# A rebuilt prologue: keys and values computed among the first attention steps, in a cross-attention and mixture-of-experts kernel

## The edit

Each of Wk, Wq and Wv/Wo gets high and low halves of its own, and the raw weights are loaded straight to where the low half will stand, in halves of 512 columns, each with its own semaphore. Keys K0, K1 and K2 stay in the prologue; K3 to K7 and all V go between events of the first steps (`EARLY`), and the splits with them. The zeros of the key blocks are written two pairs at a time, those of the values by VectorE. S waits only for its own keys. The warm-up matmuls go from 16 to 4 and 4. The tails of the values are split in events of their own (VH, VL). The order of the events of a step (`STEP`) is another, and each engine, GpSimd too now, has its own table of shifts. The statistics of the slot embeddings (SA) are cut into five events. PV waits for its own T and the tail's. `b_pick` and `b_row` (the biases of the experts as a matmul) have 128 rows instead of 48.

```diff
-WARM = 16
+WK, WV, WQ, WO = range(4)
+LOW_DVE = ((WK, 0), (WK, 1), (WQ, 0))
 PROLOGUE = [
-    ('K', 0), ('split', 1), ('zeros',), ('K', 2), ('K', 1), ('K', 3), ('K', 4), ('K', 5), ('LN', 0), ('XN', 0),
-    ('K', 6), ('K', 7), ('split', 2), ('V', 0, 0, 0), ('xT', 0, 0), ('V', 0, 0, 1), ('xT', 0, 1), ('V', 0, 1, 1),
-    ('V', 0, 1, 0), ('mask',), ('Q', 0, 0), ('Q', 0, 1), ('V', 1, 0, 0), ('V', 1, 0, 1), ('V', 1, 1, 1),
-    ('V', 1, 1, 0), ('split', 3),
+    ("cT", 0), ("zeros", 0), ("warm", 4), ("zeros", 1), ("split", WK, 0), ("LN", 0), ("cT", 1), ("bk",),
+    ("split", WQ, 0), ("K", 0), ("XN", 0), ("warm", 4), ("K", 1), ("xT", 0, 0), ("xT", 0, 1), ("mask",),
+    ("split", WK, 1), ("Q", 0, 0), ("K", 2), ("zeros", 3), ("split", WV, 0),
 ]
+EARLY = {
+    ("Q", 1, 0): [("K", 4)],
+    ("R", 0, 1): [("split", WQ, 1), ("K", 6), ("cT4",), ("V", 0, 0, 0), ("K", 7), ("V", 0, 0, 1), ("split", WV, 1)],
+    ("LN", 1): [("VH", 0, 0), ("VL", 0, 0)],
+    ("Q", 2, 1): [("VH", 0, 1), ("V", 1, 0, 0), ("VL", 0, 1)],
+    ("S", 1, 1, 1): [("V", 1, 0, 1)],
+    ("R", 1, 1): [("VH", 1, 0), ("VL", 1, 0), ("V", 1, 1, 0), ("V", 1, 1, 1), ("V", 0, 1, 0)],
+    ("S", 2, 0, 1): [("VH", 1, 1), ("VL", 1, 1)],
+    ("S", 3, 1, 0): [("split", WO, 0)],
+    ("S", 0, 0, 1): [("zeros", 2), ("K", 5)],
+    ("S", 4, 0, 0): [("split", WO, 1)],
+    ("Q", 2, 0): [("V", 0, 1, 1)],
+    ("XN", 1): [("XB", 0)],
+    ("Q", 1, 1): [("K", 3)],
+    ("S", 0, 0, 0): [("Q", 0, 1)],
+}
-STEP = "R1 LN S00 S01 PV0 T0 Q0 R0 PV1 XN Q1 S10 T1 T2 Y0 Y1 S11 xT0 xT1"
-LATER_DVE = {'R': 3.5, 'T': 0.5, 'SB': 2, 'SA': 2, 'PV': 1, 'XN': -1}
-LATER_ACT = {'S': 3.5, 'Q': 0.5, 'seT': -1, 'T': 0.5}
-N2_AT = 20
+STEP = "R1 S00 S01 PV0 T0 LN R0 PV1 Q0 XN S10 Q1 T2 S11 T1 xT0 Y0 xT1 Y1"
+LATER_DVE = {
+    "R": 3.5, "T": 0.5, "SB": 2, "SA": 2, "PV": 1, "XN": -1, ("K", 2): -1, ("Q", 0, 0): -2, ("VL", 0, 0): 3,
+    ("K", 5): 1, ("VH", 0, 0): 3, ("K", 1): -3, ("K", 4): -1, "xT1": -1, ("VL", 1, 1): -3, "S10": -2,
+    ("split", WO, 1): -1,
+}
+LATER_ACT = {
+    "S": 3.5, "Q": 0.5, "seT": -1, "T": 0.5, "PV0": -1, ("K", 1): -3, "S10": 4.5, "S01": 4.5, "T1": -0.5,
+    ("V", 0, 0, 0): -1, "Y0": -3, ("cT", 0): 2, ("XB", 0): 1, "LN": -1, ("Q", 0, 1): 2, "xT0": -1,
+    ("XN", 0): -2, ("VL", 0, 0): -2, "T0": -1.5, "xT1": -2,
+}
+LATER_POOL = {
+    "R1": 1, "SA": -0.5, "S10": -1, "T1": 5, "Q0": 1, "SB": -2, ("zeros", 0): -3, "PV1": 3, "Q1": 1, "XN": -3,
+    "xT1": -0.5, "T0": 2, "Y1": -2,
+}
+N2_AT = 19
...
+def part(ev):
+    return {"S": lambda: f"S{ev[2]}{ev[3]}", "T": lambda: f"T{ev[2]}", "Q": lambda: f"Q{ev[2]}",
+            "PV": lambda: f"PV{ev[2]}", "R": lambda: f"R{ev[2]}", "Y": lambda: f"Y{ev[2]}",
+            "xT": lambda: f"xT{ev[2]}"}.get(ev[0], lambda: ev[0])()
...
-    at = [i + by.get(ev, by.get(ev[0], 0)) for i, ev in enumerate(order)]
+    at = [i + by.get(ev, by.get(part(ev), by.get(ev[0], 0))) for i, ev in enumerate(order)]
...
-    attention = attention_schedule(GROUPS, QUADS)
+    attention = []
+    for ev in attention_schedule(GROUPS, QUADS):
+        attention += EARLY.get(ev, []) + [ev]
...
-    norms = [("SA",)] + [("SB", t) for t in range(ST)]
+    norms = [("SA", k) for k in range(ST // 2 + 1)] + [("SB", t) for t in range(ST)]
...
+    def weight_halves(stack, name, shape):
+        high = sb(stack, name + "_high", shape, F32R)
+        at = -(-nc.sbuf_base // 32) * 32
+        low = sb(stack, name + "_low", shape, F32R)
+        return [high, low, nc.alloc_sbuf_tensor_at(name + "_raw", shape, F32, offset=at)]
...
-    wkq = halves(top, "wkq", [P, KD, DM])
+    wkq = weight_halves(top, "wkq", [P, KD, DM])
-    wvo = halves(att, "wvo", [P, 2 * DM])
+    wvo = weight_halves(att, "wvo", [P, 2 * DM])
-    wraw = sb(pro, "wraw", [P, 2, 2 * DM])
+    wk = weight_halves(pro, "wk", [P, KD, DM])
-    b_pick = small("b_pick", 0, 0, [32 + E, E, P], F32R)
-    b_row = small("b_row", 1, 0, [32 + E, BW], F32R)
+    b_pick = small("b_pick", 0, 0, [P, E, P], F32R)
+    b_row = small("b_row", 1, 0, [P, BW], F32R)
...
-        load_weights(0)
+        load_half(WK, 0)
         sp.dma_start(bk_c[:], bk.rearrange("(m p) -> p m", p=P)).then_inc(d_bk, 16)
         sp.dma_start(x1[:, 0:2], x_t[:, 0:2]).then_inc(d_x, 16)
-        load_weights(1)
-        load_weights(2)
+        load_half(WQ, 0)
...
+        load_half(WK, 1)
         sp.dma_start(mask_u8[:], mask.rearrange("a b (t p) k -> p (a b t) k", p=P)).then_inc(d_mask, 16)
+        load_half(WV, 0)
+        load_half(WQ, 1)
+        load_half(WV, 1)
...
+        wait_done(sp, LAST_V)
+        sp.dma_start(wo[2], Wo.rearrange("(k p) n -> p k n", p=P)).then_inc(d_w[WO][0], 16)
...
-                if s_i == 0:
-                    wait_used(pe, ("K", PAIRS - 1))
-                    pe.wait_ge(zeros_ready, 1)
+                if n < QUADS and j == 0:
+                    wait_used(pe, ("K", p))
+                    pe.wait_ge(zeros_ready, n + 1)
...
-                pe.wait_ge(t_high, t_no[("T", n, 2)] + 1)
+                both = max(t_no["T", n, pp], t_no["T", n, 2]) + 1
+                pe.wait_ge(t_high, both)
                 if n == 0:
                     pe.wait_ge(v_low, 2 * B)
+                    pe.wait_ge(vm_zeros, 2)
+                    wait_used(pe, LAST_V)
```

More of the change, by code:

```diff
@@ L76, in attention_schedule, with in_order @@
     return order
+def part(ev):
+    return {"S": lambda: f"S{ev[2]}{ev[3]}", "T": lambda: f"T{ev[2]}", "Q": lambda: f"Q{ev[2]}",
+            "PV": lambda: f"PV{ev[2]}", "R": lambda: f"R{ev[2]}", "Y": lambda: f"Y{ev[2]}",
+            "xT": lambda: f"xT{ev[2]}"}.get(ev[0], lambda: ev[0])()
 def later(order, by):
-    at = [i + by.get(ev, by.get(ev[0], 0)) for i, ev in enumerate(order)]
+    at = [i + by.get(ev, by.get(part(ev), by.get(ev[0], 0))) for i, ev in enumerate(order)]
     return [order[i] for i in sorted(range(len(order)), key=lambda i: (at[i], i))]
+def in_order(order, *numbers):
+    for no in numbers:
+        kept = [no[ev] for ev in order if ev in no]
+        assert kept == sorted(kept), "an engine's events leave the order of the counts that it raises"
 def program(nc, io):
@@ L113, in program @@
     assert D == 2 * P and DM == 1024 and ES == 1024 and F == 512 and B == 2 and T4 <= P
-    prologue = [("cT", k) for k in range(KD)] + [("warm", WARM)] + PROLOGUE
-    assert {ev for ev in PROLOGUE if ev[0] in "KV"} == {("K", p) for p in range(PAIRS)} | {
-        ("V", b, c, t) for b in range(B) for c in range(2) for t in range(2)}
-    attention = attention_schedule(GROUPS, QUADS)
+    prologue = list(PROLOGUE)
+    attention = []
+    for ev in attention_schedule(GROUPS, QUADS):
+        attention += EARLY.get(ev, []) + [ev]
     last_q, last_y = attention.index(("Q", GROUPS * QUADS - 1, 1)), attention.index(("Y", GROUPS - 1, 0))
@@ L131, in program @@
     attention = head + tail + attention[last_y:]
-    attention_dve = later(attention, LATER_DVE)
-    attention_act = later(attention, LATER_ACT)
+    before_ffn = prologue + attention
+    order_dve, order_act, order_pool = (later(before_ffn, by) for by in (LATER_DVE, LATER_ACT, LATER_POOL))
+    first = [ev for ev in prologue + attention if ev[0] in ("K", "V")]
+    assert sorted(first) == sorted([("K", p) for p in range(PAIRS)] + [
+        ("V", b, c, t) for b in range(B) for c in range(2) for t in range(2)])
+    LAST_K, LAST_V = [[ev for ev in first if ev[0] == kind][-1] for kind in ("K", "V")]
     logits = []
@@ L174, in program @@
         if ev[0] == "V":
-            v_no[ev] = len(v_no)
-            if ev[3] == 1:
-                tail_no[ev] = len(tail_no)
+            (tail_no if ev[3] else v_no)[ev] = len(tail_no if ev[3] else v_no)
         if ev[0] in ("cT", "K", "xT", "Q", "PV", "seT", "x2T", "sT", "HT"):
             high_no[ev] = len(high_no)
+    r_no = {ev: i for i, ev in enumerate(ev for ev in before_ffn if ev[0] == "R")}
+    in_order(order_dve, acc_no, s_no, t_no, r_no)
+    in_order(order_act, high_no, s_no, t_no, v_no)
+    in_order(order_pool, r_no)
+    in_order(later(logits + slots, LATER_SLOTS_DVE), acc_no)
+    in_order(later(experts, LATER_EXPERTS_DVE) + combine, acc_no)
     top = ExitStack()
@@ L319, in acc @@
         return ps[:, NS + NT + no % NA, :]
[L322 to L325, removed]
+    d_ctx, d_bk, d_x, d_x_rest, d_small, d_bo, d_mask, d_gain, d_se = (sem(s) for s in (
+        "d_ctx", "d_bk", "d_x", "d_x_rest", "d_small", "d_bo", "d_mask", "d_gain", "d_se"))
+    d_w = [[sem(f"d_w{w}_first"), sem(f"d_w{w}_second")] for w in ("k", "v", "q", "o")]
     d_raw = [sem(f"d_raw{i}") for i in range(RAW)]
@@ L333, in program @@
     acc_full, acc_high, acc_free = sem("acc_full"), sem("acc_high"), sem("acc_free")
-    split_high, split_low, late_low = sem("split_high"), sem("split_low"), sem("late_low")
-    v_ready, v_high, v_low = sem("v_ready"), sem("v_high"), sem("v_low")
+    split_high = [sem(f"w{w}_high") for w in ("k", "v", "q", "o")]
+    split_low = [sem(f"w{w}_low") for w in ("k", "v", "q", "o")]
```

(99 more changed lines are left out.)

91 lines of the change are left out of this document (49 added, 42 removed).

## The computation

```python
# x (2,1024,256), ctx (2,154,256), mask (1,1,1024,154) bool
def xattn(x_q, ctx, mask, Wq, bq, Wk, bk, Wv, bv, Wo, bo):      # 16 heads of 64
    q = heads(x_q @ Wq + bq); k = heads(ctx @ Wk + bk); v = heads(ctx @ Wv + bv)
    p = softmax(where(mask, -1e30, q @ k.T / 8))
    return merge(p @ v) @ Wo + bo
def ffn(x, ...):                                                # 16 experts x 64 slots
    x = layernorm(x, norm_g, norm_b)
    se = layernorm(slot_embeds, slot_g, slot_b) * scale
    logits = x @ se.T                                           # (2,1024,1024)
    dispatch, combine = softmax(logits, tokens), softmax(logits, slots)
    slots = dispatch.T @ x
    h = gelu(slots @ Wg + bg) * (slots @ Wu + bu)               # per expert
    return combine @ (h @ Wd + bd)
x = x + xattn(layernorm(x), ctx, ...)
x = x + ffn(layernorm(x), ...)
```

## The kernel as it stood

| | |
|---|---|
| median of 3 runs | 626.82 us |
| the profiled execution, its own time | 631.37 us |
| its span in the trace | 629.6 us |
| mean granted TensorE clock | 0.967 |
| TensorE matmul busy | 572.9 us, 91% of the span |
| VectorE busy | 481.6 us, 76% |
| ScalarE busy | 394.8 us, 63% |
| GpSimd busy | 323.8 us, 51% |
| DMA moved | 53.36 MB |

### One profiled run, no edit

One profiled execution on the slowest core, in us unless ns is written; L12 is line 12 of the kernel. 1 busy time (PEld: TensorE's weight loads), 2 busy tenths in 40 slices (PEclk: granted clock), 3 DMA queues, 4 the chain that ended last, 5 costly groups with the idle time before them and its releaser, 6 DMA issues.

```text
span 629.6 us, 11863 instructions
## 1 busy us (share of the span) xinstructions
PE 572.9 (91%) x3888; PEld 511.8 (81%) x3888; DVE 481.6 (76%) x1335; ACT 394.8 (63%) x1054; POOL 323.8 (51%) x324
## 2 busy tenths in 40 slices
PE   7697999999979999899888985999879999979998
PEld 3577999999979999899876764988747777769998
DVE  3666877787886978886757998898797999964553
ACT  3747959596864859587734535466465666564563
POOL 5817344444444444443438968666066999830000
PEclk9888999999998999999999999899988999998999
DMA  7800000000020000000002433050057888703552
GB/s 237 219 2 1 2 2 2 1 2 1 10 76 2 2 2 1 2 2 2 1 2 100 169 131 135 1 199 8 1 186 248 266 267 268 269 33 118 176 169 75
DMA packets 34828, 53.36 MB, mean 85 GB/s; under 512 B 6125, under 2 KB 21425, under 8 KB 34769
## 3 DMA queue, kind: packets, MB, share of 16 engines
q1 hardware_dynamic: 34769, 52.61, 24.8%
HBM read 42.12 MB, written 10.49 MB: 84 GB/s over the span
## 4 chain that ended last, share of the span: by engine, by line
PE 50%; DVE 20%; ACT 16%; issue 8%; POOL 5%; DMA 0%; DVEq 0%; SPq 0%; POOLq 0%; ACTq 0%
ACT expo L671 8%; PE ps L1236 8%; PE ps L1367 8%; PE ps L1322 6%; PE ps L1297 5%; PE ps L1344 4%; DVE expo L901 3%; PE ps L1268 3%; DVE qT_low L795 2%; PE ps L1171 2%; PE ps L1356 2%; ACT pT_high L685 2%; PE ps L1190 2%; DVE wkq_low L1016 2%; PE ps L1149 2%
## 5 line engine op out<-in xcount | busy, mean ns | idle before, releaser
L671 ACT ACTIVATE expo<-expo,nmin 128x154 f32<-128x154 f32 x256 | 106.2, 418 | 63.6 <-DVE nmin L901 62.9
L537 POOL TENSOR_TENSOR prob<-expo,prec 128x512 f32<-128x512 f32 x64 | 67.1, 1048 | 113.7 <-DVE prec L912 113.5
L921 DVE TENSOR_TENSOR pT_low<-ps,pT_high 128x512 fp32r<-128x512 f32 (+1 forms) x96 | 54.3, 591 | 19.4 <-ACT pT_high L685 19.2
L901 DVE CUSTOM_DVE_ANT_0 expo<-ps,maskb 128x154 f32<-128x154 f32 x256 | 66.9, 311 | 0.0
L1190 PE MATMUL ps<-kbd,qT_high 128*128 128x308 f32 x256 | 60.7, 322 | 6.0 <-DVE nmin L901 5.7
L598 POOL TENSOR_TENSOR wkq_low<-w_raw,wkq_high 128x1024 fp32r<-128x1024 f32 x16 | 50.8, 3180 | 27.2 <-ACT wkq_high L629 27.2
L685 ACT CAST pT_high<-ps 128x512 fp32r<-128x512 f32 (+1 forms) x96 | 45.9, 512 | 6.1 <-PE ps L1202 5.9
L808 DVE TENSOR_TENSOR w_gu_low<-w_raw,w_gu_high 128x1024 fp32r<-128x1024 f32 x18 | 45.4, 2533 | 4.4 <-ACT w_gu_high L629 4.2
L671 ACT ACTIVATION_READ_ACCUMULATOR expo<-expo,nmin 128x1 f32 x256 | 48.5, 189 | 0.0
L1190 PEld LDWEIGHTS ps<-kbd,qT_high 128*128 128x128 f32 x256 | 40.2, 190 | 9.7 <-DVE nmin L901 9.4
L795 DVE SCALAR_TENSOR_TENSOR qT_low<-ps,bq_c,qT_high 128x256 fp32r<-128x256 f32 x64 | 30.7, 480 | 15.9 <-ACT qT_high L607 15.8
(11 more groups left out here) (215 smaller groups left out, 1824.3 us busy)
## 6 DMA issues: line engine op xcount, KB each, us to landing
logits_dram<-lsb SPq DMA_DIRECT2D x16, 512.0 KB, 2.6
w_raw<-in_L_ffn_Wg_dram SPq DMA_DIRECT2D x16, 512.0 KB, 4.2
w_raw<-in_L_ffn_Wu_dram SPq DMA_DIRECT2D x16, 512.0 KB, 4.5
w_raw<-in_L_ffn_Wd_dram SPq DMA_DIRECT2D x16, 512.0 KB, 4.3
lraw<-logits_dram SPq DMA_DIRECT2D x16, 512.0 KB, 3.5
out_dram<-outb SPq DMA_DIRECT2D x16, 128.0 KB, 1.7
x<-in_x_dram SPq DMA_DIRECT2D x1, 1792.0 KB, 10.1
wraw<-in_L_xattn_Wk_dram SPq DMA_DIRECT2D x2, 512.0 KB, 5.7
```

Of the source, the lines that this page charges most:

```text
L537: pool.tensor_tensor(prob[:, n % 2, :, heads, :], expo[:, n % 2, pp, :, :, 0:P], prec[:, n % 2, pp].unsqueeze(3).to_broadcast([P, 2, 2, P] ...
L671: ins = act.activation(row, row, ACT.Exp, scale=-1.0, bias=nmin[:, n % 2, pp, j, h:h + 1], accum_out=psums[:, n % 2, pp, j, h:h + 1])
L901: ins = dve.tensor_tensor_reduce(out=expo[:, n % 2, pp, j, h, :], in0=ps[:, s % NS, h * SK:(h + 1) * SK], in1=maskb[:, (2 * (n // QUADS) + ...
L921: dve.tensor_tensor(pT[1][0:rows, n % 2, 2 * t:2 * t + tiles], ps[0:rows, NS + k % NT, 0:tiles * 2 * P].rearrange("p (t n) -> p t n", t=ti ...
```

## Timing with the edit

| | before | after |
|---|---|---|
| median | 626.61 us (4 runs, 626.33 to 627.47) | 601.46 us (4 runs, 601.40 to 602.48) |
| span in the trace | 629.6 us | 599.8 us |
| mean granted TensorE clock | 0.967 | 0.980 |
| TensorE matmul busy | 572.9 us, 91% | 551.3 us, 92% |
| VectorE / ScalarE / GpSimd busy | 481.6 / 394.8 / 323.8 us | 483.7 / 394.5 / 320.3 us |

A forecast was written before the change was run, and what follows sets the result against it. The prediction took TensorE to bound the attention steps, but not the stretch before them. Gains of 8, 1.5 and 2.5 us made 12 us, less 1 us for crowded first steps: 11 us, hence 616 us, range 605 to 625 us.

The forecast's parts named there:

- in the attention steps TensorE is the limit: Attention steps, 100 to 150 us: TensorE is the limit, busy 48.65 of 50 us at a granted clock of 1.00.
- the term of nothing for the new order: Attention steps: the new order of a step was given no gain.
- nothing for the bias rows: Expert biases: the full-height bias rows were given no gain.
- 8 us of waits and low clock: Before the attention steps: 8.2 us of eviction waits and low clock, of which 8 were counted as gain.
- 1.5 us of warm-up: Warm-up matmuls at the start: about 1.5 us gained, since the first weights then set the start.
- less 1 us: Crowded first steps: 1 us taken off the summed gain for waits.
- about 15 was forecast: First attention steps: five K and all V placed there lengthen them by about 15 us.
- forecast at 2.5 us: Slot-embedding statistics, 150 to 200 us: cutting them takes about 2.5 us of TensorE's one wait of 3.5 us.
- The counterargument: First steps: evictions and splits of about 18 us compete with ScalarE's exponentials; with order cost, about 631 us; chance of slower 0.12.

## Looking back

### Why the prediction was wrong

**The main cause.** The largest part of the 25.1 us is the order of the events in a step of the attention. With only the new order of events (TensorE's list and the shifts of the other engines) the kernel took 617.27 us against 628.28 us, ratio 0.9808 (0.9764 to 0.9851), or 12.0 us of 626.6. The rebuilt prologue alone gave 6.3 us (ratio 0.9899), the bias rows of 128 alone 4.2 us (0.9933), and the cut statistics alone 2.9 us (0.9953). By these ratios the four parts sum to 25.4 us; by the differences of the medians they are 11.0, 5.1, 4.0 and 2.6 us, which is 22.7 us. Either way the order is the largest.

**The step that failed: "in the attention steps TensorE is the limit", read from 48.65 us of busy time in 50.** From it came the term of nothing for the new order, which measured 12.0 us. The durations of pipelined matmuls overlap, so a list with small gaps still reads as busy. In a plain group, one with no work but the attention's, the new order took 32.1 us instead of 33.3 us, and TensorE's busy time fell from 32.56 to 31.87 us with the same matmuls, while its weight loads stayed at 31.7 us. The chain of waits gave a sign of it before any run: between 120 and 150 us exponentials held 30.3% of it, the largest share, and outside the output projection there was next to no TensorE on it. The loop there was exponentials, the eviction of the queries behind them in ScalarE's list, their low half on VectorE, scores, row minima. That this loop set the pace is argued from the chain and not shown: in another plain group of the same kernel TensorE held over three quarters of the chain, and the group still took 33.1 us. The Trainium skill, page "Perfetto Trace Analysis", section "Identifying the Most-Contended Engine", says that the busy share of matmuls is no good measure of how near TensorE is to its limit; this trace agrees, since 97.8% busy left 1.2 us of 33.3 to be had.

**The same step failed a second time by standing for all the steps.** The 50 us that it was read from held plain groups only. With the new order alone the steps from the first output projection to the last were about 12.3 us shorter, and three plain groups gave only 3.4 us of that. The three groups in which VectorE also normalizes the slot embeddings gave 6.3 us and the last group, in which the pipeline empties, 2.5 us. In the trace before, TensorE was busy 34.20 of 38.30, 33.82 of 35.70 and 32.78 of 34.60 us in the first three and 26.56 of 31.10 us in the last.

**The order did more where VectorE had extra work.** In the two groups in which VectorE applies the norm of the slot embeddings, the new order alone saved 2.6 and 2.4 us (35.7 to 33.1 and 34.6 to 32.2 us), at about the same granted clock in the first (0.96 and 0.97) and the full clock in the second. With TensorE's list alone and the old shifts the kernel gained 8.5 us, with the shifts alone 3.3 us; either brought a plain group to 32.3 to 32.6 us. Which single position in the list carries it was not tried.

**The second step that failed: nothing for the bias rows.** The biases of the experts, added by matmuls of 128 rows instead of 48 with no other change, gave 4.2 us (2.6 to 5.8). Each start next to a 48-row matmul had come about 0.1 us late, four times for each of 16 experts, 6.3 us in all; TensorE's waits for VectorE in front of these matmuls took 3.5 us of it back, from 1.5 to 5.0 us.

**The prologue, forecast at 8 us of waits and low clock plus 1.5 us of warm-up, less 1 us: right in direction, and in size partly by luck.** The scores began 23.7 us earlier, the keys and values then lengthened the first steps by 14.9 us (about 15 was forecast), and the first output projection came 8.8 us earlier. The forecast's own figures do not meet: scores 20 us earlier less steps 15 us longer leaves 5 us, and not 8 plus 1.5. The stretch was also read too short. The values do not end at 41.6 us: their matmuls run on to the first scores at 44.2 us, so that the same sum gives 10.8 us of waits and low clock, and not 8.2. And alone the prologue brought the first output projection forward by only 5.5 us; some 2.5 us needed the new order as well, which the forecast did not see; up to there the granted clock was 0.96 with the prologue alone and 1.00 with the whole change. How much of it is the shorter warm-up was not separated.

**The statistics of the slot embeddings, forecast at 2.5 us: right in size, within a wide interval.** Cut into five they gave 2.9 us alone (interval 0.8 to 5.1 us). The group with them fell by 4.7 us, and later groups took about 1.2 us back, net of a gain of 0.8 us in the next. With the new order less is handed on: the four groups from there on were 32.2, 33.6, 32.2 and 32.3 us with the whole change, against 37.0, 33.1, 32.2 and 32.1 us with the new order alone, which is 4.8 us won in the first and 0.7 us lost behind it.

**The counterargument, crowded first steps up to 631 us, did not come.** ScalarE was busy 47.84 of 55.90 us in the first steps after, and they stretched by what was expected.

### What to carry to other kernels

Before TensorE is called the limit, set the busy time of its matmuls beside that of its weight loads and beside the chain of waits in the same stretch. At 98% busy it had 1.2 us of 33.3 in a plain group that a reordering of lists got back; the loads, 31.7 us in both kernels, left that room visible, and the chain named a candidate but not the size. Do it for each kind of stretch: the groups with extra work and the last group held most of what the reordering gave. In a software pipeline with in-order engines, look for the eviction that stands behind a row of other work in a list (here that of the queries behind the exponentials); here the reordering paid most where an engine had occasional extra work, though which move did it was not tried. Work taken out of a prologue and put among the steps returns only what the prologue lost in waits and clock, here 8.8 of 23.7 us.

### What the runs showed of the hardware

In this kernel a matmul whose operands have 48 rows was not cheaper than one with 128, and dearer in its place. Two 512-column bias matmuls of 48 rows held TensorE for 0.67 us and those of 128 rows, the rest being zeros, for 0.47 us. The Trainium skill, page "TensorE: Matmul & The Clock Gate", section "LDWEIGHTS (loading the stationary operand)", says that a weight load of 32 rows takes as long as one of 128. The trace agrees on the load itself, 184 ns with 48 rows and 188 ns with 128. But ahead of the 48-row load the trace before shows the loader idle for 0.35 us, and with 128 rows that wait is not listed. Weight loads before:

```profile
505.89 0.29 PEld L1327 LDWEIGHTS ps<-b_row,b_pick 48*128 48x128 f32 x2 [0.35 <-issue]
```

and with 128 rows:

```profile
502.49 0.41 PEld L1326 LDWEIGHTS ps<-b_row,b_pick 128*128 128x128 f32 x2
```

The delay is not one of any height other than 128, nor of changing height. Within a pair of 48-row matmuls the second started 336 ns after the first, where two of 128 rows stood 234 ns apart. And in the attention, matmuls of 104 rows stand between matmuls of 128 rows with 256 columns each, and they and their neighbours start 0.12 us apart, as two of 128 rows do (medians 117 to 121 ns). Before:

```profile
159.16 0.28 PE L1222 MATMUL ps<-pT_high,vt_high 104*128 104x256 f32 x1
159.28 0.40 PE L1220 MATMUL ps<-pT_high,vm_low 128*128 128x256 f32 x2
```

The runs show the later starts with 48 rows, not their cause; heights other than 48, 104 and 128 were not compared.

The long block of statistics on VectorE also cost clock. In the trace before, TensorE waited 3.5 us behind it, and the granted clock was then 0.50, the level of 1.2 GHz, from 185.9 to 192.7 us; six query matmuls took 1.65 us instead of 0.71 us, and the group 38.3 us at a mean of 0.94. With the block cut the group took 33.6 us at 1.00, the full level of 2.4 GHz. With only the prologue rebuilt the block and the wait of 3.5 us were there too, and the clock fell again, but for half as long, from 182.6 to 186.0 us, of which 1.0 us lay in this group; the group took 37.2 us. So of the 4.7 us that the cut gave this group, at least 1.1 us can be put down to the clock. The same wait was followed by a long fall in one trace and a short one in the other, and the runs do not show why.
